# Two attention layers: a third PSUM bank for turned probabilities, and one bank for all outputs of layer 1

## The diff under test

The scores of layer 1 keep banks 0 to 2. Bank 3 (FILL_A) becomes a third bank for turned tiles, so a turn waits for the copy of the third turn before it, not the second. All outputs of layer 1 lie side by side in bank 6 (OUT), also the intermediate q of the `near1` heads, which are now all copied by VectorE. Since one bank holds all three pages, a set waits until the page before it has been read (`page1_ready`). Sets, pages, outputs and scales stand in later slots; the split of the last set is one tile before the last turn and three behind it, where it was two and two; set 5 stands behind the last turn. The copies of turned tiles go by a fixed string of letters, 15 to ScalarE and 10 to VectorE, where they alternated (13 and 12).

```diff
--- before.py
+++ after.py
@@ -54,7 +54,9 @@
 
 def evacuator(u):
 
-    return "act" if (u % 2 if u < H0 else (u - H0) % 2 == 0) else "dve"
+    if u < H0:
+        return "act" if u % 2 else "dve"
+    return "act" if "AAAADDAADAAADAADADAADADDD"[u - H0] == "A" else "dve"
 
 
 FP32_KEYS0 = 2
@@ -84,14 +86,13 @@
 
 SETS1 = ((TAIL,), tuple((kv, 0) for kv in EVEN), tuple((kv, 1) for kv in EVEN), tuple((kv, 0) for kv in ODD),
          tuple((kv, 1) for kv in ODD), tuple((kv, 2) for kv in EVEN), tuple((kv, 2) for kv in ODD))
-SLOT_SET1 = {8: 0, 12: 1, 14: 2, 17: 3, 21: 4, N1: 5}
-
-PAGES1 = ((0, slice(0, P), 4), (1, slice(0, P + OVER), 5), (0, slice(P, 2 * P), 7))
-PLACE_I1 = {0: (0, 0), 1: (1, 0), 2: (0, P)}
+SLOT_SET1 = {11: 0, 13: 1, 15: 2, 18: 3, 23: 4, SLOTS1 - 1: 5}
+
+PAGES1 = (4, 5, 7)
 SCALES1 = (slice(0, P), slice(P, 2 * P + OVER), slice(2 * P + OVER, ROWS1))
-SLOT_SCALE1 = (16, 20, SLOTS1 - 1)
-SLOT_PAGE1 = {18: 0, 22: 1}
-SLOT_OUTPUT1 = {19: 0, 23: 1}
+SLOT_SCALE1 = (18, 20, SLOTS1 - 1)
+SLOT_PAGE1 = {19: 0, 23: 1}
+SLOT_OUTPUT1 = {20: 0, 25: 1}
 
 
 def set_of(tile):
@@ -112,7 +113,7 @@
 
 PIECES1 = ((3, slice(0, 1), 3), (0, slice(0, KV1), 13), (1, slice(0, KV1), 17), (2, slice(0, KV1, 2), 20),
            (2, slice(1, KV1, 2), 24))
-SLOT_PIECE1 = {5: 0, 15: 1, 19: 2, 22: 3, N1: 4}
+SLOT_PIECE1 = {15: 0, 16: 1, 18: 2, 22: 3, N1: 4}
 
 
 TURNS = [(0, n, j) for n, j in enumerate(JOBS0)] + [(1, s, j) for s, j in slots1()]
@@ -144,14 +145,13 @@
             return stack.enter_context(nc.sbuf_tensor(name, shape, dt))
 
         banks = [ctx.enter_context(nc.psum_tensor(f"bank{i}", [P, 512], F32)) for i in range(8)]
-        SCORES, SCORES1, TURN = banks[0:4], banks[0:3], banks[4:6]
+        SCORES, TURN = banks[0:4], banks[4:6]
+        SCORES1, TURN1 = banks[0:3], [*TURN, banks[3]]
         OUT, FILL_A, FILL_B = banks[6], banks[3], banks[7]
         X1_BANKS = [banks[0], FILL_B]
         OUT0 = [OUT, banks[1]]
         K0_BANKS, V0_BANKS = [FILL_A, FILL_B, OUT, FILL_B], [OUT, FILL_B, FILL_B]
         CTX_BANKS = [banks[0], banks[1], banks[2], banks[6]]
-        NEAR1_BANKS = {NEAR1[0]: OUT, NEAR1[1]: FILL_A, NEAR1[2]: OUT}
-        OUT1 = [OUT, FILL_A]
         V1_BANK = TURN[1]
         Q0_BANK, Q1_BANKS = TURN[0], [*TURN, OUT, FILL_A]
 
@@ -247,7 +247,7 @@
 
         def turn_bank(n):
 
-            return TURN[n % 2]
+            return TURN[n % 2] if n < len(JOBS0) else TURN1[(n - len(JOBS0)) % 3]
 
         def wait_copied(eng, n):
 
@@ -267,7 +267,7 @@
         def copy_near(eng, copy, kv):
 
             eng.wait_ge(near1_done, NEAR1.index(kv) + 1)
-            copy(q1_stack[0:3 * DH1, kv, :, :], NEAR1_BANKS[kv][0:3 * DH1, 0:G1 * TQ].rearrange("p (g q) -> p g q", g=G1)) \
+            copy(q1_stack[0:3 * DH1, kv, :, :], OUT[0:3 * DH1, 0:G1 * TQ].rearrange("p (g q) -> p g q", g=G1)) \
                 .then_inc(near1_ready[kv], 1)
 
         def copy_turned(eng, copy, n, u, name):
@@ -412,8 +412,10 @@
                 if n < 2:
                     pe.wait_ge(v1_ready, 1)
                     pe.wait_ge(q0_ready, 2)
-                if n >= 2:
+                if 2 <= n < len(JOBS0):
                     wait_copied(pe, n - 2)
+                elif n >= len(JOBS0) + 3:
+                    wait_copied(pe, n - 3)
                 if kind == "head":
                     width = TQ if i < H0 else P
                     for t in range(KT):
@@ -610,8 +612,10 @@
                     pe.wait_ge(q1_hi_ready, G1)
                     pe.wait_ge(q1_lo_ready, G1)
                     pe.wait_ge(picks_ready, 1)
+                else:
+                    pe.wait_ge(near1_ready[NEAR1[NEAR1.index(kv) - 1]], 1)
                 for part, q in enumerate((q1_hi, q1_lo)):
-                    ins = nc.tensor.matmul(NEAR1_BANKS[kv][0:3 * DH1, 0:G1 * TQ], picks[:, NEAR1.index(kv), part, :],
+                    ins = nc.tensor.matmul(OUT[0:3 * DH1, 0:G1 * TQ], picks[:, NEAR1.index(kv), part, :],
                                            q[:, :, :].rearrange("p g q -> p (g q)"), start=(part == 0), stop=(part == 1))
                 ins.then_inc(near1_done, 1)
 
@@ -619,6 +623,8 @@
 
 
                 tiles = [tile for tile in SETS1[n] if tile == TAIL or tile[0] in kvs]
+                if n >= PAGES1[0]:
+                    pe.wait_ge(page1_ready, 1 if n < PAGES1[1] else 2)
                 for tile in tiles:
                     wait_copied(pe, TURN_OF["head", H0 + SLOT_OF[tile]])
                 for t in range(KT):
@@ -627,15 +633,14 @@
                         if tile == TAIL:
                             for kv in range(KV1):
                                 j = kv // 2
-                                ins = nc.tensor.matmul(OUT1[1][32 * j:32 * (j + 1), P:P + OVER], v1[0:KP, t, kv, :],
+                                ins = nc.tensor.matmul(OUT[32 * j:32 * (j + 1), 3 * P:ROWS1], v1[0:KP, t, kv, :],
                                                        probs_t[:, kv * OVER:(kv + 1) * OVER], start=(kv % 2 == 0 and t == 0),
                                                        stop=(kv % 2 == 1 and t == KT - 1), skip_group_check=True)
                         else:
                             kv, i = tile
                             j, e = kv // 2, kv % 2
-                            bank, column = PLACE_I1[i]
-                            ins = nc.tensor.matmul(OUT1[bank][32 * j:32 * (j + 1), column:column + P], v1[0:KP, t, kv, :],
-                                                   probs_t, start=(n == 1 and t == 0), stop=(e == 1 and t == KT - 1),
+                            ins = nc.tensor.matmul(OUT[32 * j:32 * (j + 1), i * P:(i + 1) * P], v1[0:KP, t, kv, :],
+                                                   probs_t, start=False, stop=(e == 1 and t == KT - 1),
                                                    skip_group_check=True)
                 if SETS1[n][-1] == tiles[-1]:
                     ins.then_inc(pv1_done, 1)
@@ -667,13 +672,13 @@
                     near1(s)
                 for n, job in turns_of(1, s):
                     if n == TURN_OF["head", H0 + N1 - 1]:
-                        values_by_probs1(6, ODD[:2])
+                        values_by_probs1(6, ODD[:1])
                     turn(n, job)
                 if s in SLOT_SET1:
                     values_by_probs1(SLOT_SET1[s])
                 if s in SLOT_OUTPUT1:
                     output1(SLOT_OUTPUT1[s])
-            values_by_probs1(6, ODD[2:])
+            values_by_probs1(6, ODD[1:])
             output1(2)
             output1(3)
 
@@ -772,8 +777,6 @@
                     evacuate(n, job)
                 if s < N1:
                     exp(H0 + s, SCORES1[s % len(SCORES1)])
-                if s == NEAR1[1]:
-                    copy_near(act, copy, s)
 
         @block.vector
         def _(dve):
@@ -897,14 +900,13 @@
 
             def page1(page):
 
-                bank, columns, sets = PAGES1[page]
                 wait_copied(dve, TURN_OF["scale1", page])
-                dve.wait_ge(pv1_done, sets)
-                parts = [(page * P, columns.start, SCALES1[page].start, P)]
+                dve.wait_ge(pv1_done, PAGES1[page])
+                parts = [(page * P, SCALES1[page].start, P)]
                 if page == 1:
-                    parts.append((3 * P, columns.start + P, SCALES1[page].start + P, OVER))
-                for out, column, scale, n in parts:
-                    ins = nc.vector.tensor_tensor(outT1[:, out:out + n], OUT1[bank][:, column:column + n], scaleT1[:, scale:scale + n],
+                    parts.append((3 * P, SCALES1[page].start + P, OVER))
+                for out, scale, n in parts:
+                    ins = nc.vector.tensor_tensor(outT1[:, out:out + n], OUT[:, out:out + n], scaleT1[:, scale:scale + n],
                                                   ALU.mult)
                 ins.then_inc(page1_ready, 1)
 
@@ -919,7 +921,7 @@
                     mask_and_max(H0 + s, P, SCORES1[s % len(SCORES1)], mask1[:, i, :], 1.0)
                 if s == 0:
                     query1_lo(G1 - 1)
-                if s in (NEAR1[0], NEAR1[2]):
+                if s in NEAR1:
                     copy_near(dve, nc.vector.tensor_copy, s)
                 for n, job in turns_of(1, s):
                     evacuate(n, job)
```

## The computation

```python
q = (hidden @ Wq + bq).reshape(b, l, KVH, GROUPS, HD).transpose(0, 2, 3, 1, 4)
k = (enc @ Wk + bk).reshape(b, s, KVH, HD).transpose(0, 2, 1, 3)
v = (enc @ Wv + bv).reshape(b, s, KVH, HD).transpose(0, 2, 1, 3)
scores = einsum('bkgld,bksd->bkgls', q, k) / sqrt(HD) + mask
attn = softmax(scores)
out = einsum('bkgls,bksd->bkgld', attn, v)
out = out.transpose(0, 3, 1, 2, 4).reshape(b, l, H) @ Wo + bo
x = out + hidden
return (x - mean(x)) * rsqrt(var(x) + EPS) * gamma + beta
```

## Where the time went without the edit

| | |
|---|---|
| time, median of 3 runs | 103.1 us (102.51 to 106.16) |
| time of the profiled execution | 101.62 us |
| its span on the slowest core (core 5) | 99.6 us |
| spans of the 8 cores | 97.2 to 99.6 us |
| TensorE busy | 84.0 us (84%) |
| VectorE busy | 51.1 us (51%) |
| ScalarE busy | 45.7 us (46%) |
| chain that ended last, by engine | PE 60%, issue 13%, DVE 9%, DMA 8%, ACT 4% |
| L783 mask and row extreme, x41 | mean 549 ns |
| L699 exponential, x41 | mean 563 ns |
| L282 copy of a turned tile by VectorE, x20 | mean 517 ns |
| L683 copy of a turned tile by ScalarE, x21 | mean 463 ns |

### Profiler output for the unedited kernel

How to read it: one execution, slowest core, us unless ns; L and a number is a source line. 1 busy time by engine, 2 the same in 40 slices (tenths; PEclk the granted TensorE clock), 3 DMA queues, 4 the chain that set the end, 5 groups by cost and what they waited for, 6 DMA issues and landing times.

```text
span 99.6 us, 2065 instructions; the slowest of 8 cores (97.2 to 99.6 us)
## 1 busy us (share of the span) xinstructions
PE 84.0 (84%) x751; PEld 68.0 (68%) x751; DVE 51.1 (51%) x166; ACT 45.7 (46%) x132; POOL 21.0 (21%) x38
## 2 busy tenths in 40 slices
PE   3957659998999999999999999979998889795700
PEld 3945459967578886868879899857776658473100
DVE  0000981952794832838731335988968464661270
ACT  5000124501896644868711045887978665642000
POOL 7600354000086901019500303010001010000020
PEclk9999995899999999999999999999999999999995
DMA  1989999999983040699783000450000000000002
GB/s 28 256 201 308 247 212 395 275 226 400 355 317 161 16 149 0 90 174 305 286 127 106 0 0 3 161 130 0 0 7 0 0 0 0 7 0 0 0 0 82
DMA packets 4292, 12.51 MB, mean 126 GB/s; under 512 B 616, under 2 KB 1960, under 8 KB 3852
## 3 DMA queue, kind: packets, MB, share of 16 engines
q1 hardware_dynamic: 4284, 12.39, 43.6%
HBM read 10.87 MB, written 0.99 MB: 119 GB/s over the span
## 4 chain that ended last, share of the span: by engine, by line
PE 60%; issue 13%; DVE 9%; DMA 8%; ACT 4%; SPq 1%; POOLq 1%; POOL 0%; DVEq 0%; ACTq 0%
PE bank L364 14%; PE bank L420 9%; DMA ctx_tok<-in_ctx 8%; PE bank L380 5%; PE bank L574 4%; PE bank L371 4%; PE bank L513 3%; PE bank L482 3%; PE bank L637 3%; PE bank L603 3%; PE bank L445 3%; ACT probs L699 3%; PE bank L496 2%; DVE bank L783 2%; DVE stats L813 2%
## 5 line engine op out<-in xcount | busy, mean ns | idle before, releaser
L783 DVE CUSTOM_DVE_ANT_0 bank<-bank,mask 128x361 f32<-128x361 f32 (+1 forms) x41 | 21.3, 549 | 9.3 <-PE bank L603 6.4
L699 ACT ACTIVATE probs<-bank,nmax 128x361 f32<-128x361 f32 (+1 forms) x41 | 22.8, 563 | 6.3 <-DVE nmax L783 6.0
L420 PEld LDWEIGHTS bank<-cols,probs 128*121 128x121 f32 (+1 forms) x123 | 17.2, 184 | 3.5 <-issue 1.9
L420 PE MATMUL bank<-cols,probs 128*121 128x128 f32 (+1 forms) x123 | 19.1, 275 | 0.6 <-DVE probsT L282 0.4
L282 DVE COPY probsT<-bank 121x384 f32<-121x384 f32 (+1 forms) x20 | 10.3, 517 | 5.2 <-PE bank L420 5.1
L683 ACT ACTIVATE probsT<-bank 121x384 f32<-121x384 f32 (+1 forms) x21 | 9.7, 463 | 4.3 <-PE bank L420 4.2
L603 PE MATMUL bank<-k_stack,q_stack 96*128 96x362 f32 x21 | 9.4, 446 | 0.7 <-ACT q_stack L683 0.7
L699 ACT ACTIVATION_READ_ACCUMULATOR probs<-bank,nmax 128x1 f32 (+1 forms) x41 | 8.2, 201 | 0.0
L265 POOL TENSOR_TENSOR wv_lo<-wv,wv_hi 128x1024 fp32r<-128x1024 f32 x2 | 4.7, 2366 | 12.4 <-ACT wv_hi L683 12.4
L813 DVE BATCH_NORM_STATS2 stats<-ctx_tok 121x6 f32<-121x512 f32 x3 | 2.1, 686 | 10.0 <-DMA ctx_tok<-in_ctx 10.0
L637 PE MATMUL bank<-probsT,v 121*32 121x128 f32 x144 | 6.0, 276 | 0.8 <-ACT probsT L683 0.8
(11 more groups left out here) (109 smaller groups left out, 141.3 us busy)
## 6 DMA issues: line engine op xcount, KB each, us to landing
wo<-in_wo SPq DMA_DIRECT2D x2, 1024.0 KB, 14.3
wq<-in_wq SPq DMA_DIRECT2D x2, 512.0 KB, 10.9
wv<-in_wv SPq DMA_DIRECT2D x2, 512.0 KB, 16.1
wq<-in_wq SPq DMA_DIRECT2D x1, 1024.0 KB, 20.0
ctx_tok<-in_ctx SPq DMA_DIRECT2D x3, 256.0 KB, 8.1
wk<-in_wk SPq DMA_DIRECT2D x1, 768.0 KB, 13.5
ctxT<-in_ctxT SPq DMA_DIRECT2D x1, 728.0 KB, 6.5
mask<-in_mask SPq DMA_DIRECT2D x1, 722.0 KB, 21.0
```

Source lines behind the costliest of these rows:

```text
L420: ins = nc.tensor.transpose(turn_bank(n)[0:KP, t * width:(t + 1) * width], probs[0:width, i % NPROBS, t * KP:(t + 1) * KP], ident[0:width, ...
L699: nc.scalar.activation(probs[0:rows_n, u % NPROBS, 0:TK], bank[0:rows_n, 0:TK], ACT.Exp, bias=nmax[0:rows_n, u:u + 1], scale=-1.0, accum_o ...
L783: nc.vector.tensor_tensor_reduce(out=bank[0:rows_n, 0:TK], in0=bank[0:rows_n, 0:TK], in1=mask, scale=scale, scalar=F32_MAX, op0=ALU.add, o ...
```

## Timing with the edit

The kernel now needs 5.6% less time.

| | before | after |
|---|---|---|
| time, median of 4 runs each | 104.63 us | 97.32 us |
| lowest time | 102.51 us | 96.44 us |
| spans of the 8 cores, profiled execution | 97.2 to 99.6 us | 92.8 to 95.4 us |
| first to last mask of layer 1, median of 8 cores | 26.23 us | 21.23 us |
| last mask to the last multiplication, median of 8 cores | 9.07 us | 8.99 us |

The change made the kernel faster: ratio 0.9438, 95% interval 0.9304 to 0.9573. The ratio leaves out runs in which a whole die ran at a lower granted clock, and both medians above contain such runs. The stretch from the start of the first mask of layer 1 to the start of the last one shows the effect far more sharply than the total. Before, all eight cores lie between 26.23 and 26.25 us. After, six of them lie between 21.20 and 21.37 us and the other two at 21.63 and 21.83.

What follows compares the result with a forecast made beforehand. No engine was full in layer 1's loop, so TensorE's waits and queue order counted. Savings of 0.6 + 0.2 + 0.4 + 0.7 less 0.5 made 1.4 us, plus perhaps 0.3 from fewer pushed-back scores: 101.4 us, range 99.8 to 103.3.

Steps and rivals of the forecast that it cites:

- the size of TensorE's waits: Middle of layer 1's attention loop: TensorE waits 1.2 us for scaled outputs and 0.8 us for copied tiles before value sets.
- small waits that the rows don't name: Layer 1's loop: waits loosened by a third turn bank and the new split of copies, estimated at 0.4 us together.
- The third turn bank: Layer 1's loop: a third bank for turned tiles, with the new split of copies, saves an estimated 0.4 us.
- The outputs and sets: Layer 1's loop: second output two slots behind its page saves 0.6 us; value sets one or more slots later, 0.2 us.
- The end: After the last exponential: full set moved behind the last turn, which starts some 0.8 us earlier; gain about 0.7 us.
- What was added: Before the last mask the second page's read stalls VectorE 0.4 us; the last three copies, all on VectorE, cost 0.1 us.
- The way to the other side: Layer 1: one output bank serializes sets and page reads, exponentials set the pace; 104.0 us; slower by over 2% given 0.06.

## Looking back

### Why the prediction was wrong

The prediction said 101.4 us, between 99.8 and 103.3, a gain of 1.7 us, and held a change within 2% for likelier (0.55) than a gain over 2% (0.39). Measured were 97.3 us, a ratio of 0.9438, with 5.1 us gained from the first mask of layer 1 to the end. The way was right, and the size was a third of what came. By the ratio the whole kernel gained some 5.8 us of 103.1; where the last 0.7 us lie was not found, and the times scatter by as much.

**The main cause of the measured outcome.** In layer 1's loop, instructions in TensorE's queue waited for something that another engine had not finished, and held up the scores behind them; the change took most of these waits away, above all by later slots. From the first to the last mask of layer 1 (the loop) the time fell from 26.23 to 21.23 us, and the listed waits before TensorE's weight loads from 6.8 to 2.2 us. With nothing but five value sets put back to their old places in TensorE's program, 1.35 us were lost; with all slots put back, 3.1. Loop less waits stayed between 19.0 and 19.5 us in eight kernels, but that alone proves little: TensorE's work hardly changed, so a shorter loop must show as less idle time, on VectorE and ScalarE too. The remaining 0.4 us of the 5.0 are mostly the product with wo for the second output, which now stands behind the last scores and took about 0.5 us ahead of them before.

**The shares.** With all slots put back alone the kernel took 99.8 us and 3.1 us of the 5.1 were lost. With the third turn bank taken away alone it took 98.6 us and 1.6 us were lost. With the copies alternating again it lost 0.8 us. The slots are thus the largest part. Of them the slots of value sets 0 to 4 are worth 1.35 us. The other 1.7 are left, by subtraction, for the later scales, reciprocals, pages and outputs and the order at the end. Some 0.35 us more came from the one output bank with all copies of the intermediate q on VectorE: every kernel with them had at least that much less between the first and the eighth mask, wherever its slots stood and whether it had two turn banks or three. The parts overlap, so their sum is more than 5.1.

**The step that failed: the size of TensorE's waits.** The prediction took them from the rows of TensorE's matmuls: 1.2 us before outputs and 0.8 us before value sets, and it called all others "small waits that the rows don't name", 0.4 us. Even the matmul row names more than that, in the stretch from 62 to 92 us that the prediction read:

```profile
PE bank L603 <- ACT q_stack L683: 0.7, 1, 0.7
PE bank L420 <- DVE probsT L282: 0.4, 1, 0.4
PE bank L427 <- POOL rden L299: 0.3, 1, 0.3
```

These 1.4 us are scores that wait for the copy of the intermediate q, a turn that waits for the copy of an earlier one, and a turn of the reciprocals. And a matmul row hides much of the idle time, since the modelled ends of matmuls run into it. The weight-load row of the loop on the same core showed 6.8 us, 3.5 of them under the name "issue". Of these, 1.9 us stood before turns and 0.5 us before the turned reciprocals. The Trainium skill says in "Perfetto Trace Analysis", section "Identifying the Most-Contended Engine", that the matmul row's busy share is no good measure of the room left because matmuls are pipelined, and to take the achieved share of peak arithmetic and the busy share of weight loads instead. The trace agrees: the matmul row was busy 23.23 us of the 26.24 before and 21.06 of the 21.22 after, so its idle time fell by 2.9 us where the loop fell by 5.0; the weight-load row's listed waits fell by 4.6.

**The third turn bank.** It was put, with the split of copies, at 0.4 us. The bank measured 1.1 to 1.6 us, and the split 0.2 to 0.8. A turn that waits for the copy of the second turn before it holds up everything behind it in TensorE's queue. At 82.32 us of the kernel before such a turn stood 0.63 us, and VectorE, which needed the scores behind it and the set that followed it, stood 1.39 us.

**The outputs and sets.** The prediction counted the wait before the second output as saved (0.6 us) and the first output's not, whose page and product moved by one slot each. Both fell away. The weight-load row had 1.5 us for the two, and the product itself left the loop. Sets one to three slots later were put at 0.2 us and measured 1.35.

**The end.** The prediction gave 0.7 us for moving a full set behind the last turn. Measured from the last mask on, the end gained 0.08 us. The last turn came 2.48 us after the last mask instead of 2.64, as the second output now stands ahead of it in the place of set 5. Behind the turn, set 5 took the place of the wait for the copy.

**What was added.** The second page read was to stall VectorE by 0.4 us. It stood 0.18 us. The three last copies, all on VectorE, were to cost 0.1 us and cost nothing to be seen: VectorE still waited 0.74 us for the last turn. So the 0.5 us set against the gain were too much.

**The way to the other side.** It had the exponentials setting the pace, and a stall of a full set in the shared output bank. Neither came: ScalarE was busy 19.84 us of the loop's 26.24 before, so there was room, and 19.23 of its 21.22 after. Only now are the engines nearly full together (TensorE's matmuls 99% of the loop, ScalarE 91%, VectorE 85%), and 1.2 of TensorE's last 2.2 us of waits are for exponentials.

### What to carry to other kernels

Where several engines pass tiles round in a fixed order, read the idle time of TensorE's weight-load row in the stretch, "issue" included, line by line. That sum is the most that better spacing can win; here 4.6 of its 6.8 us went, and the loop fell by 5.0, the rest being work moved out of it. Then read where the time falls, instruction by instruction: a part that gives nothing in the first eight tiles can give over 1 us later. Every consumer in TensorE's queue (a turn into a bank still being copied, a set behind its last copy, a product behind its scaled page, a turned scale behind its reciprocals) blocks the scores that feed the other engines. So give each of them a slot or two of distance, and a buffer more where the distance can't be had.

### What the runs showed of the hardware

A value set takes TensorE the same time whether it holds one, two or four heads. In the timelines a set of four heads (24 records, changed kernel) began at 81.41 and the next instruction at 82.20, a set of two (12 records, kernel before) at 88.68 and the next at 89.46, and a set of one (6 records, changed kernel) at 84.41 and the next at 85.18: 0.79, 0.78 and 0.77 us. The first of these, from the changed kernel:

```profile
81.41 0.86 PE L642 MATMUL bank<-probsT,v 121*32 121x128 f32 x24
...
82.20 0.43 PE L605 MATMUL bank<-k_stack,q_stack 96*128 96x362 f32 x1
```

The heads of a set write to different groups of 32 output rows. Splitting a set cost its whole time again. The Trainium skill says in "TensorEngine Tiling (Array Packing)", section "Key Properties", that tiles of the array work independently and in parallel, and these three times agree.

The same loop with the same work runs alike on all cores to 0.02 us in the kernel before, while the spans of the same execution differ by 2.4 us. In the changed kernel two cores took 0.4 and 0.6 us more than the median, at the same clock (1.00); why was not found. Where a theory concerns one stretch, the stretch's own length tells apart what the total can't.

Not settled: the one output bank and the copies of the intermediate q, all on VectorE, were part of every run with a part of the change. What they gave together shows at the eighth mask (some 0.35 us), but neither was taken away alone, nor was any one of the scales, reciprocals, pages and outputs put back alone.
